# Recurrence warmed up over twelve steps in place of sixteen, with seven of its first twelve chunks loaded during the end of the first stage

### What does this kernel compute?

```python
def _L0_conv_ref(x, weights):                  # on _ln_c(x), degree 8
    xf = jnp.tanh(xf) * (np.sqrt(2 * degree + 1) + EPS)
    y = jnp.einsum('bid,iod->bo', _hermite_basis(xf, degree), weights)
...
def _L0_ffn_ref(x, W, V, gamma, beta):
    Wx = jnp.einsum('bti,hi->bth', x, W)
    flat = Wx.reshape(B * T, H)
    mean = jnp.mean(flat, axis=0)
    var = jnp.var(flat, axis=0)
    Wx = ((flat - mean) * jax.lax.rsqrt(var + BN_EPS) * gamma + beta).reshape(B, T, H)
    Vt = V.T
    def step(yt, wx_t):
        yt = jax.nn.sigmoid(wx_t + yt @ Vt)
        return (yt, yt)
    y0 = jnp.zeros((B, H), dtype=Wx.dtype)
    _, ys = jax.lax.scan(step, y0, jnp.swapaxes(Wx, 0, 1))
    return jnp.swapaxes(ys, 0, 1)
...
x = x + _L0_conv_ref(_ln_c(x), L0_conv_weights)
t = _to_tokens(x)
t = t + _L0_ffn_ref(_ln_t(t), ...)
x = _from_tokens(t, x)
# layer 1: a depthwise 4x4 blur, then experts on the top 8 tokens of each (softmax over tokens)
```

### Which lines change?

The warm-up leaves out its first 4 of 16 steps (SKIP), so a row's first 4 tokens of the first warm-up chunk are not loaded and every count of steps is 4 lower. The 12 chunk buffers are allocated in another order, so that the last four lie in memory that stage a does not use, and three others lie over tiles of stage a that are no longer used once its last x1 is there. Four chunks are loaded in stage a from step 248 of SyncE's loop (TILES - IMG_TILES) on, three at step 258 (TILES + 2), ahead of the last wx store; the other five stay at the start of stage b.

```diff
+        SKIP = 4
...
-        chunk = [[sb(f"chunk{k}_{i}", [P, GROUP, CHUNK, IMG_H], scope=scope_b) for i in range(RING_B)]
-                 for k in range(STREAMS)]
+        PRELOADED = ((0, 0), (1, 0), (2, 0), (0, 1))
+        LOADED_LAST = ((1, 1), (2, 1), (0, 2))
+        PLACES = ((3, 0), *LOADED_LAST, (3, 1), (3, 2), (1, 2), (2, 2), *PRELOADED)
+        chunk = [[None] * RING_B for k in range(STREAMS)]
+        for k, i in PLACES:
+            chunk[k][i] = sb(f"chunk{k}_{i}", [P, GROUP, CHUNK, IMG_H], scope=scope_b)
...
+        def load_chunk(sp, k, q):
+            skipped = SKIP if q == 0 else 0
+            sp.dma_start(by_image(chunk_at(k, q)[:, :, skipped:CHUNK, :]), steps_of(wx_dram, k, q)[:, :, skipped * IMG_H:CHUNK * IMG_H])\
+              .then_inc(chunk_loaded[k][q % RING_B], 16)
...
# stage a, SyncE's loop
             def step(r, c, has):
 
+                if isinstance(r, int) and c == TILES - IMG_TILES:
+
+                    for k in range(2):
+                        sp.wait_ge(wx_stored[k], 16 + 16 * (3 * GROUP // 2))
+                    sp.sem_inc(passed, 1)
+                    for k, q in PRELOADED:
+                        load_chunk(sp, k, q)
+                if isinstance(r, int) and c == TILES + 2:
+
+                    sp.wait_ge(conv_done, TILES)
+                    sp.wait_ge(x1_ready, TILES)
+                    sp.sem_inc(passed, 1)
+                    for k, q in LOADED_LAST:
+                        load_chunk(sp, k, q)
...
# stage b, SyncE
             for q in range(RING_B):
-                for k in range(STREAMS):
-                    load(k, q)
+                for k in range(STREAMS - 1, -1, -1):
+                    if (k, q) not in PRELOADED + LOADED_LAST:
+                        load_chunk(sp, k, q)
...
                     for k in range(STREAMS):
-                        sp.wait_ge(state_ready[k], CHUNK * (q + 1))
+                        sp.wait_ge(state_ready[k], CHUNK * (q + 1) - SKIP)
...
-                            sp.wait_ge(product_done[k], CHUNK * (q + 1))
+                            sp.wait_ge(product_done[k], CHUNK * (q + 1) - SKIP)
...
# stage b, TensorE and VectorE (ScalarE in the same way)
-            for n in range(1, STEPS):
+            for n in range(SKIP + 1, STEPS):
...
-                act.activation(tokens_at(k, 0), tokens_at(k, 0), ACT.Sigmoid, bias=norm_b[:], scale=norm_a[:])\
+                act.activation(tokens_at(k, SKIP), tokens_at(k, SKIP), ACT.Sigmoid, bias=norm_b[:], scale=norm_a[:])\
```

More of the change, by code:

```diff
@@ L462, in load_x3, with steps_of, by_image @@
                              img_tiles(x3_dram, q, img)).then_inc(pair_loaded[c], 16)
+        def steps_of(tensor, k, q):
+            first = (q - WARM_CHUNKS) % (IMG_W // CHUNK) * CHUNK * IMG_H
+            return tensor[k * GROUP:(k + 1) * GROUP, :, first:first + CHUNK * IMG_H].rearrange("b p n -> p b n")
+        def by_image(ap):
+            return ap.rearrange("p b s r -> p b (s r)")
+        def load_chunk(sp, k, q):
+            skipped = SKIP if q == 0 else 0
+            sp.dma_start(by_image(chunk_at(k, q)[:, :, skipped:CHUNK, :]), steps_of(wx_dram, k, q)[:, :, skipped * IMG_H:CHUNK * IMG_H])\
+              .then_inc(chunk_loaded[k][q % RING_B], 16)
         def sync_a(sp):
@@ L766, in if_again @@
             return eng.If(eng.value_load(close_count[0:1, 0:1], min_val=0, max_val=P) < P)
[L768 to L774, removed]
         def sync_b(sp):
-            def load(k, q):
-                sp.dma_start(by_image(chunk_at(k, q)), steps_of(wx_dram, k, q)).then_inc(chunk_loaded[k][q % RING_B], 16)
             for q in range(RING_B):
-                for k in range(STREAMS):
-                    load(k, q)
+                for k in range(STREAMS - 1, -1, -1):
+                    if (k, q) not in PRELOADED + LOADED_LAST:
+                        load_chunk(sp, k, q)
             for q in range(CHUNKS):
@@ L793, in sync_b @@
                         else:
-                            sp.wait_ge(product_done[k], CHUNK * (q + 1))
+                            sp.wait_ge(product_done[k], CHUNK * (q + 1) - SKIP)
                         if q >= WARM_CHUNKS:
                             sp.wait_ge(chunk_stored[k], 16 * (q - WARM_CHUNKS + 1))
-                        load(k, q + RING_B)
+                        load_chunk(sp, k, q + RING_B)
             for k in range(STREAMS):
@@ L819, in tensor_b @@
                     else:
-                        pe.wait_ge(state_ready[k], n)
+                        pe.wait_ge(state_ready[k], n - SKIP)
                         before = tokens_at(k, n - 1)
@@ L836, in vector_b @@
                         dve.wait_ge(chunk_loaded[k][n // CHUNK % RING_B], 16 * (n // CHUNK // RING_B + 1))
-                    elif n == 1:
+                    elif n == SKIP + 1:
                         dve.wait_ge(chunk_loaded[k][0], 16)
                     if n == WARM:
-                        dve.wait_ge(state_ready[k], WARM)
+                        dve.wait_ge(state_ready[k], WARM - SKIP)
                         dve.wait_ge(first_cleared, STREAMS)
@@ L843, in vector_b @@
                            .then_inc(first_ready, 1)
-                    dve.wait_ge(product_done[k], n)
+                    dve.wait_ge(product_done[k], n - SKIP)
                     dve.scalar_tensor_tensor(tokens_at(k, n), tokens_at(k, n), norm_a[:],
@@ L849, in vector_b @@
             for k in range(STREAMS):
-                dve.wait_ge(state_ready[k], STEPS)
+                dve.wait_ge(state_ready[k], STEPS - SKIP)
                 if k:
@@ L883, in scalar_b @@
                 act.wait_ge(chunk_loaded[k][0], 16)
-                act.activation(tokens_at(k, 0), tokens_at(k, 0), ACT.Sigmoid, bias=norm_b[:], scale=norm_a[:])\
+                act.activation(tokens_at(k, SKIP), tokens_at(k, SKIP), ACT.Sigmoid, bias=norm_b[:], scale=norm_a[:])\
                    .then_inc(state_ready[k], 1)
-            for n in range(1, STEPS):
+            for n in range(SKIP + 1, STEPS):
                 for k in range(STREAMS):
-                    act.wait_ge(preact_ready[k], n)
+                    act.wait_ge(preact_ready[k], n - SKIP)
                     act.activation(tokens_at(k, n), tokens_at(k, n), ACT.Sigmoid, bias=norm_b[:]).then_inc(state_ready[k], 1)
```

### What does the profiler show before the change?

One profiled execution on the slowest core, in us unless ns is written; L12 is line 12 of the kernel. 1 busy time (PEld: TensorE's weight loads), 2 busy tenths in 40 slices (PEclk: granted clock), 3 DMA queues, 4 the chain that ended last, 5 costly groups with the idle time before them and its releaser, 6 DMA issues. The chain is left out here.

```text
span 5122.6 us, 77282 instructions
## 1 busy us (share of the span) xinstructions
PE 4349.1 (85%) x15969; PEld 2402.9 (47%) x15969; DVE 4026.2 (79%) x12736; ACT 1733.7 (34%) x3883; POOL 2081.0 (41%) x2516
## 2 busy tenths in 40 slices
PE   8999999999999999999988856777777777844777
PEld 4444444444444444444433325555565555622333
DVE  8999999999999999999986755877878787841444
ACT  2222222222222222222216744555555555620000
POOL 3333333333333333333320006777777777730000
PEclk9999999999999999999998977889898998967666
DMA  2333333333333333333339996878777787759999
GB/s 75 110 103 100 108 95 109 93 109 92 111 93 108 107 96 111 92 107 95 109 92 373 394 397 223 254 224 250 232 242 244 234 251 223 249 177 353 367 413 383
DMA packets 497497, 973.40 MB, mean 190 GB/s; under 512 B 111216, under 2 KB 113712, under 8 KB 484848
## 3 DMA queue, kind: packets, MB, share of 16 engines
q1 hardware_dynamic: 492528, 960.58, 57.6%
q0 software_dynamic: 4608, 9.58, 0.8%
HBM read 530.62 MB, written 439.35 MB: 189 GB/s over the span
## 5 line engine op out<-in xcount | busy, mean ns | idle before, releaser
L546 PE MATMUL psum<-basis,herm 128*128 128x512 f32 x4608 | 2146.5, 593 | 0.0
L546 PEld LDWEIGHTS psum<-basis,herm 128*128 128x128 f32 x4608 | 820.6, 191 | 737.0 <-issue 671.4
L702 DVE SCALAR_TENSOR_TENSOR basis<-z,basis 128x512 f32<-128x512 f32 x1792 | 1127.6, 676 | 0.0
L597 ACT ACTIVATE z<-psum 128x512 f32<-128x512 f32 x256 | 152.8, 597 | 1938.0 <-PE psum L532 1938.0
L625 POOL TENSOR_TENSOR rstd<-var_eps,minus_half 128x4 f32<-128x4 f32 x512 | 680.3, 1329 | 40.2
L623 POOL TENSOR_TENSOR var_eps<-moments,eps_t 128x4 f32<-128x4 f32 x256 | 141.0, 551 | 1339.7 <-DVE moments L680 908.6
L1060 PE MATMUL psum<-band,blur_in 128*128 128x320 f32 (+4 forms) x2944 | 656.2, 376 | 0.0
L1060 PEld LDWEIGHTS psum<-band,blur_in 128*128 128x128 f32 x2944 | 535.1, 207 | 111.2 <-issue 21.2
L1103 ACT ACTIVATE blur_in<-blur_in,shift_c,root 128x128 f32<-128x128 f32 x1024 | 421.3, 482 | 393.3 <-POOL shift_c L1172 393.2
L675 DVE BATCH_NORM_STATS2 sub_stats<-psum 128x6 f32<-128x128 f32 x2048 | 451.6, 281 | 2.9 <-PE psum L563 1.7
L1168 POOL TENSOR_TENSOR root<-var_sum,half 128x8 f32<-128x8 f32 (+1 forms) x263 | 424.4, 1614 | 1.7 <-POOL minus_c L1162 0.6
(11 more groups left out here) (140 smaller groups left out, 5295.9 us busy)
## 6 DMA issues: line engine op xcount, KB each, us to landing
chunk<-wx_dram SPq DMA_DIRECT2D x40, 2048.0 KB, 19.7
token_dram<-tokens SPq DMA_DIRECT2D x256, 260.0 KB, 5.3
x_in<-in_x_dram SPq DMA_DIRECT2D x256, 256.0 KB, 3.0
x_dram<-x SPq DMA_DIRECT2D x256, 256.0 KB, 2.0
rstd_rows<-rstd_dram SPq DMA_DIRECT2D x256, 256.0 KB, 3.5
wx_dram<-wx SPq DMA_DIRECT2D x32, 2048.0 KB, 6.6
y_dram<-chunk SPq DMA_DIRECT2D x32, 2048.0 KB, 18.8
x_ring<-x_dram SPq DMA_DIRECT2D x256, 256.0 KB, 4.5
```

Source lines behind the costliest of these rows:

```text
L546: mm = pe.matmul(p_conv[c % 2][:], herm[:, k, :], basis[:, c % 2, k, :], start=(k == 0), stop=(k == DEG))
L702: dve.scalar_tensor_tensor(basis[:, k, d, :], z2[:, k, :], float(CENTRE[d]), basis[:, k, d - 2, :], ALU.subtract, ALU.mult).then_inc(basis ...
```

### What were the times without the change?

| | |
|---|---|
| median of 3 runs | 5118.3 us (5110.4 to 5121.79) |
| profiled execution | 5124.5 us, span 5122.6 us |
| busy, whole span | PE 4349.1 us (85%), DVE 4026.2 (79%), ACT 1733.7 (34%), POOL 2081.0 (41%) |
| mean granted TensorE clock | 0.917 |
| moved by DMA | 973.40 MB, mean 190 GB/s |
| slices 22 to 24 of 40 (about 2690 to 3070 us) | 373, 394, 397 GB/s, DMA 9 tenths busy or more |
| rstd_rows | 3.5 us from issue to landing |
| DMA in the first 21 slices (stage a) | 2 or 3 tenths busy |
| a chunk's load / store | 2048 KB, 19.7 / 18.8 us from issue to landing |

### What did the forecast say?

The prediction took the recurrence to be bound by its transfers: 143.6 MB at 0.382 MB per us, 376 us to 3045 us, plus 3, 3 and 2 us gives 3053 us, 31 us earlier; 5118 - 31 = 5087 us, range 5073 to 5101.

### What happened to the run time?

About level: a run takes 0.46% less time than it did.

The changed kernel takes 5093.81 us (median of 5 runs, 5088.74 to 5097.85) against 5118.3 us before. The ratio is 0.9954, 95% interval 0.9944 to 0.9965, so it is faster by 0.35 to 0.56%, 18 to 29 us. The profiled execution took 5097.3 us, its span is 5095.6 us, the mean granted TensorE clock 0.915 (before 0.917), and DMA moved 969.21 MB, 4.2 MB less, which are the skipped tokens.

What follows compares the result with a forecast made beforehand.

Steps and rivals of the forecast that it cites:

- The arithmetic of the four steps is hidden, only bytes count: In the recurrence: 13 us of arithmetic go but are hidden behind the transfers, so only bytes set the time.
- this dip (20 us at 341 GB/s): In the recurrence: the queue waits for the first stores' states, for which 3 us were added.
- The 6.3 MB loaded ahead of the last wx store count in full: End of the first stage: three chunks (6.3 MB) start loading at 2669.2 us and leave 141.5 MB and the wx store.
- 376 us from 2669.2 us on, and 8 us of small terms, so the next stage starts at 3053 us: Recurrence: 143.6 MB at 0.382 MB per us, to 3045 us, plus 3, 3 and 2 us; next stage 31 us earlier.
- The barrier: Between first stage and recurrence: released by the wx store at about 2692 us in place of 2687.5, 3 us added.
- The hold-up of rstd_rows by the early loads: End of the first stage: early loads, 14 us of queue, delay these rows, used 14 us after issue; 2 us added.
- Nothing behind it changes: 5087 us: Behind the start of the next stage: all stays the same, so the 31 us gained count in full, 5118 to 5087 us.
- The serial fallback: After the recurrence: twelve steps leave a gap above tolerance, 4096 serial steps run, about 8,600 us more; unlikely, slower overall 0.03.

### Why the prediction of the time was right and its main argument was not

**The main cause.** The recurrence has two parts with different limits. Up to the first store of y the steps set the pace: a round of steps needs the first chunks of all four streams, stream 3's the last of them, and from there on a round takes 3.41 us (32 of VectorE's steps in 27.29 us). Behind that store 109 MB are left for the queue of transfers, and this took 282.9 us before and 283.2 us after. The change brought the first store forward by 30.1 us, from 2800.76 to 2770.62 us, and the next stage by 29.9 us: 13.1 us because the first round of steps ended earlier, with three streams' chunks loaded ahead, 14.7 us in the warm-up, nearly all for the four steps that are gone (13.6 us at 3.41 us each), and 2.3 us between the warm-up's end and the store. The last 2.3 us are not the change's work but luck of the traced execution: a kernel with the same steps and loads up to that store, and one more copy behind it, took 78.0 us from the start of the stage to the store in place of 75.7. The kernel went from 5118.3 to 5093.81 us, ratio 0.9954 (0.9944 to 0.9965).

**"The arithmetic of the four steps is hidden, only bytes count": wrong.** This was the step that failed. With whole first chunks, the same bytes in the same places, 16 steps in place of 12 made the recurrence's stage 378.2 in place of 363.4 us long, and the median of ten runs 5115.6 in place of 5105.97 us. The DMA share near full over nearly all of the stage misled: the queue was out of work for 4 us just ahead of the first store, while TensorE had no idle time. The prediction saw this dip (20 us at 341 GB/s) and priced it at 3 us on top of the bytes. It was the sign that there the queue waited for the steps. A copy of 2 MB put into that gap moved the first store by nothing (78.0 us behind the stage's start, as without it), and put behind the store it cost 6.2 us.

**"The 6.3 MB loaded ahead of the last wx store count in full": wrong.** With these three loads put back into the recurrence's stage the kernel took 5093.72 us, as long as with them ahead, and the next stage began 1.0 us later where the count of bytes gives 7 (6.3 MB at 0.382 MB per us, less a start of the stage 9.1 us earlier). What they free on the queue becomes idle time ahead of the first store (7 us), and they hold the barrier: the stage began at 2694.96 us, against 2685.81 us without them.

**"376 us from 2669.2 us on, and 8 us of small terms, so the next stage starts at 3053 us": it started at 3053.79 us.** That sum holds because the two limits lie close together, not because its reasons do. With the shorter warm-up alone and no early load the queue was full all the way to the first store and the steps waited for chunks as well. With four early loads both are nearly level again, and with seven the queue is 7 us ahead of need. A sum of bytes at the mean rate of before, whose 0.382 MB per us already holds an idle gap, lands within the width of that tie. That the start was hit to 1 us is luck.

**The barrier and the early loads.** The barrier was put about 4.5 us later (2692 us); it was 7.4. The hold-up of rstd_rows by the early loads was put at 2 us; the last instruction of the statistics came 0.9 us later (2688.20 against 2687.28 us), which is within the spread of single executions (2685.57 to 2688.77 us in three other kernels with these early loads, 2685.86 us in one without), and VectorE's wait for rows was 5.4 in place of 5.1 us. So no run shows that cost. The slack was real but small: with 8.4 MB in place of 5.2 MB loaded at the same place VectorE waited 8.5 us for one tile's rows and the recurrence's stage began 8.7 us later. With the full warm-up the later start ate all that seven early loads had won: 5115.6 us against 5115.97 us before. A likely reason for the wait is order. SyncE waits for the 2 KB of rstd before it issues the row load: around the early loads the two issues are 9.5 us apart (2588.61 and 2598.13 us), before the change 2.9 us (2583.95 and 2586.89 us). The Trainium skill, "DMA: Bandwidth & Descriptors", section "Queues, rings and completion order", says that each DMA engine consumes a ring's descriptors in order; these two pairs of issues agree with it.

**"Nothing behind it changes: 5087 us": not quite, and the cause is open.** Of the 29.9 us the profiled spans keep 27.0 and the medians 24.5; that, and not the start of the next stage, is nearly all of why the time is 6.8 us above the forecast. The same is missing in each comparison of a kernel with 12 steps and one with 16: with the skip alone the next stage starts 16.2 us earlier and the median is 10.7 us lower, and with whole first chunks 16 steps in place of 12 start it 16.5 us later and add 9.6 us to the median. Between kernels with the same number of steps nothing is missing (16 steps with and without early loads: 0.1 us by the start, 0.4 by the medians). So by the medians four steps are worth about 10 us, and 15 in the traced executions. Where the other 5 to 7 us go the traces do not show: the last stage took 393.9 us from its first matmul to the end in place of 387.7, the two stages ahead of it 1648.0 in place of 1651.2, but over six other kernels these times lie between 387 and 394 us and between 1639 and 1652 us, without order by the number of steps.

**The serial fallback**, named as the way to slower, did not run: in all kernels here the stage behind the recurrence follows the last y store, so with 12 steps too the gap stayed within the tolerance.

### What carries over to other kernels?

Cut a transfer-bound stage at the points where the queue runs dry: ahead of such a point a saved step counts and a saved byte may not, behind it the reverse. A mean DMA share over the stage hides this; a table of 5 us stretches around the first store shows it, and so does comparing the time from that store to the end of the stage in both traces, which was 283 us in seven kernels and 289 in the eighth, the one with 2 MB more there. Compare untraced runs as well: here they gave four steps 10 us where the traces gave 15. The Trainium skill, "Perfetto Trace Analysis", section "Optimization Strategy", has the same advice, to look for the gaps of the limiting resource within its stretch and what ends them; the gap of 4 us before and 7 us after, ended by the steps, agrees. Loads moved into an earlier stage are free only as far as that stage's own short round trips on the same queue have slack: with 5.2 MB the stage's last instruction came no later here than single executions differ, with 8.4 MB it came 9.9 and 11.5 us later in two kernels.

### What did the runs show of the hardware?

The queue ran at 386 to 387 GB/s with loads alone and at about 400 GB/s, in places 409, with loads and stores mixed, at a DMA share of 1.04 to 1.05 in both. A copy of 2 MB from DRAM to DRAM cost the full queue 6.2 us, near what a 2 MB load costs (5.4 us at 387 GB/s), though it both reads and writes DRAM. The copy is known from one execution.

At the crossing from warm-up to the run, where each stream waits for its copied first state, TensorE's granted clock fell. In the kernel before it went to 0.50 (1.2 GHz in place of 2.4) between 2770 and 2775 us, behind 5 us in which TensorE was busy for 2.71; the four streams' first states are there 2.3, 2.8 and 3.2 us apart, where a step of one stream otherwise takes 0.85 us. In the changed kernel the clock fell only as the last stream crossed (0.96 between 2740 and 2745 us, 0.70 in the next 5 us), and they are 2.3 us apart all through. That is 1.4 of the 2.3 us won between the warm-up's end and the first store. It differs from execution to execution: the kernel with the copy behind the first store is the same as the changed one up to that store, and its four streams crossed in 8.4 us in place of 6.9. Of the five others two crossed in 6.9 us and three in 8.5 to 8.8 us, the kernel before in 8.3 us.
